# Two cross-attention stages: steps written out, the key split moved, and 64x64 tiles for scores and row maxima in the masked one

## The chip, the cores and the metric

The kernel runs on one core of one Trainium2 chip. The metric is the device time of one execution in microseconds; the time before is the median of three runs.

## What is computed

Four transformer layers on x (16 batches, 256 rows, 128 columns), each an attention and a feed-forward part added to x. The change touches the attention of layers 0 and 3 alone, which is cross attention with 16 heads of 8 columns over a context of 1601 rows; layer 3 has a mask. Cut to that:

```python
x = x + _L0_xattn_ref(_layernorm(x, axis=-1), ctx_1024, ctx_1024, ...)
...
x = x + _L3_xattn_ref(_layernorm(x, axis=-1), ctx_1024, ctx_1024, mask_Bx1xSxS2_ik1, ...)

q = split_heads(query @ Wq.T + bq)
k = split_heads(key @ Wk.T + bk)
v = split_heads(value @ Wv.T + bv)
attn = jnp.einsum('bhqd,bhkd->bhqk', q, k) * hd ** (-0.5)
attn = jnp.where(mask == 0, jnp.float32(-1000000000.0), attn)
p = jax.nn.softmax(attn, axis=-1)
out = jnp.einsum('bhqk,bhkd->bhqd', p, v)
```

## The kernel before

`cross_attention_layer` (L3101) writes the queries of all batches to DRAM as six bf16 terms and calls `attention_stage` (L486), once for layer 0 and once, with `masked`, for layer 3. Each engine there runs its own list of **steps** i = -2 to 16. In step i the scores, exponentials and products of batch i are made (flag `exp`), the row maxima of batch i + 1 (`top`), the key projection of batch i + 2 (`prep`), and the rest of batch i - 1 (`fin`). `run_steps` (L448) writes out steps -2, -1, 0 and 13 to 16 and puts steps 1 to 12 into a loop of six rounds with two steps each. In the loop, waits compare with a register that is worked out before (`own_wait`, L68, also raises a semaphore `passed`).

A step has 52 **slots** (`NSLOT`): four quads of heads times 13 tiles of up to 128 keys; the last tile has 65 keys. PE (`emit`, L931) does in a slot, in this order: in layer 3 the mask (`hide`, L849: four matmuls of 64x64 tiles by 512 columns with a unit matrix, which put 0 or -2^100 into two PSUM banks g = 0, 1); the scores (`score`, L837: for e = 0, 1 and g = 0, 1 one matmul, 50 rows from row group g by 256 columns); a pair of row-maximum matmuls (`top_scores`, L880); where `SHARED` has an entry for the slot, a projection or a transpose; the product of the slot before (`product`, L868); and, in 12 of the 52 slots, a second pair of row-maximum matmuls (64 pairs in all). The three banks of `ring_ps` go around in this order, and `free_bank` (L826) waits for the exponential, or the copy, that last read a bank. ACT makes the two exponentials of a slot (L688); DVE takes row maxima out of `mx_ps`, in layer 3 with the mask `MB` added (L753).

The maxima go back to the scores by way of DRAM: `load_max` (L569) on SP stores them to `mrow` and loads them into two rows of `QE`. Keys: ACT adds the bias to the projected keys (L704), POOL splits them into three bf16 parts (L668 to L674), SP stores the parts as six terms (L604) and loads them into `K6` pair by pair (`load_half`, L560). On SP the stores, `load_half` and `load_max` of a step follow each other.

In layer 3 POOL also makes the masks with `convert` (L619): first the transposed one of batch i + 1 (`MT` in three pieces, and `MTS`, the same with its two halves of rows exchanged by DMA), then the query-major one of batch i + 2 (`MB`, two pieces, through the same buffer `mask_in`), and only then the key split.

Of the kernel before, what the change touches and what calls it, by code (L numbers as in the profile page):

```python
# [11 lines left out]
ALU = mybir.AluOpType  # L12
AX = mybir.AxisListType

P = 128
B, S, D = 16, 256, 128
# [6 lines left out]
KT = (S2 + P - 1) // P  # L23
# [373 lines left out]
class Step:  # L397
# [30 lines left out]
    def previous(self):  # L428

        if self.i.r is None and self.i.c - 1 in FLAGS:  # L430
            return Step(self.i - 1, 1 - self.u, **FLAGS[self.i.c - 1])
        return Step(self.i - 1, 1 - self.u)
# [15 lines left out]
def run_steps(engine, emit):  # L448

    def at(i):  # L450
        return Count(None, 0, i)

    for i in (-2, -1, 0):
        emit(Step(at(i), i % 2, **FLAGS[i]))
    with engine.Fori(0, 6) as r:
        for v in range(2):
            emit(Step(Count(r, 2, 1 + v), (1 + v) % 2))
    emit(Step(at(13), 1))
    for i in (14, 15, 16):
        emit(Step(at(i), i % 2, **FLAGS[i]))  # L460
# [25 lines left out]
def attention_stage(nc, stage, A, R, w, qs, ks, mrow, masked):  # L486
    SCALE = float(HD) ** -0.5
    X = R["X"]
    with Scope(nc, stage) as sc:
# [124 lines left out]
        def _(pool):  # L614
# [7 lines left out]
            def emit(s):  # L622
                if masked and s.top:
# [4 lines left out]
                    for n in range(3):  # L628
# [16 lines left out]
                        if n < 2:  # L645
                            own_wait(pool, mt_done, b * 3 + n + 1, passed)
                            for g in range(2):
                                pool.dma_start(MTS[1 - s.u][64 - 64 * g:128 - 64 * g, 6 * n:6 * n + 6, :],
                                               MT[1 - s.u][64 * g:64 * g + 64, 6 * n:6 * n + 6, :])\
                                    .then_inc(mts_loaded, 16)  # L650
                if masked and s.prep:
# [10 lines left out]
                if s.prep:  # L662
                    b = s.i + 2
                    if masked:
                        own_wait(pool, mb_done, b * 2 + 2, passed)
                    own_wait(pool, done["k"], count("k", 3, b), passed)
                    own_wait(pool, ks_stored, b * (16 * NTERM), passed)
                    nc.gpsimd.tensor_copy(kpart[0][:, :], k32[:, :]).then_inc(split, 1)  # L668
                    own_wait(pool, split, b * 4 + 1, passed)
                    nc.gpsimd.tensor_tensor(k32[:, :], k32[:, :], kpart[0][:, :], ALU.subtract).then_inc(split, 1)  # L670
                    own_wait(pool, split, b * 4 + 2, passed)
                    nc.gpsimd.tensor_copy(kpart[1][:, :], k32[:, :]).then_inc(split, 1)
                    own_wait(pool, split, b * 4 + 3, passed)
                    nc.gpsimd.tensor_tensor(kpart[2][:, :], k32[:, :], kpart[1][:, :], ALU.subtract).then_inc(split, 1)  # L674
# [147 lines left out]
        def _(pe):  # L822
# [14 lines left out]
            def score(s, slot, g, e):  # L837
# [4 lines left out]
                last = nc.tensor.matmul(bank(slot, "s", g)[0:rows, e * S:(e + 1) * S],  # L842
                                        K6[s.u][part, pair, t * P:t * P + rows],
# [2385 lines left out]
```

## Time and profile before

| | us |
|---|---|
| median of 3 runs (6389.32 to 6403.9) | 6397.09 |
| the profiled execution's own time | 6410.33 |
| its span, first to last instruction | 6408.7 |
| PE matmul busy | 4963.8 |
| DVE busy | 3694.8 |
| ACT busy | 3045.3 |
| POOL busy | 1352.5 |

The span is shared by eight stages, of which the two cross-attention stages are the changed ones. Busy shares over the whole span mix these stages; the stages are read by themselves below. Names of tiles begin with L for a layer whose number is left out, so that `L_at_ring` is the ring of banks of layer 0 or 3 alike.

### The profile page before, as it was taken

What the parts mean: (1) busy time and instruction counts of PE and PEld (TensorE: products, weight loads), DVE (VectorE), ACT (ScalarE), POOL (GpSimd) and SP (SyncE); (2) the same over time, 40 slices, a digit from 0 to 9 for tenths busy, and PEclk for the clock granted to TensorE, in tenths of its full rate; (3) what the DMA queues carried; (4) which work ended last, traced back from release to release, by engine and by line L of the source; (5) the groups of instructions that cost most, each with busy time, mean ns of one, the idle gap of its engine ahead of it and who ended that gap; (6) DMA issues with size and microseconds to landing.
All of it is one profiled execution on the core that took longest, in us unless ns stands there. A gap on an engine that the chain in (4) does not pass through costs nothing. (4 is left out here: it accounts for less than half of the span.)

```text
span 6408.7 us, 132065 instructions
## 1 busy us (share of the span) xinstructions
PE 4963.8 (77%) x43784; PEld 2704.8 (42%) x43784; DVE 3694.8 (58%) x10243; ACT 3045.3 (48%) x5808; POOL 1352.5 (21%) x912
## 2 busy tenths in 40 slices
PE   3898999965777569999976497343898889889956
PEld 1333333323444259989875365231232323333324
DVE  5887888847566434444441233125676667667638
ACT  1777777872333223333332244111465556566654
POOL 1111111102333110000006200333343424343202
PEclk7999999987677679999987798675899889999976
DMA  3433334401000142222214221224434443444200
GB/s 104 97 84 79 79 79 83 79 2 36 16 20 15 26 112 67 66 67 64 69 44 129 63 72 46 71 61 121 108 102 102 103 92 87 109 103 100 56 4 13
DMA packets 350472, 453.77 MB, mean 71 GB/s; under 512 B 31112, under 2 KB 269872, under 8 KB 349824
## 3 DMA queue, kind: packets, MB, share of 16 engines
q1 hardware_dynamic: 323984, 355.24, 23.6%
q0 software_dynamic: 25856, 90.29, 5.0%
q8 instruction: 375, 6.14, 0.4%
q14 instruction: 257, 2.11, 0.1%
HBM read 308.79 MB, written 124.05 MB: 68 GB/s over the span
## 5 line engine op out<-in xcount | busy, mean ns | idle before, releaser
L688 ACT ACTIVATE L_at_E<-L_at_ring 128x512 f32<-128x512 f32 (+1 forms) x3328 | 1805.0, 594 | 895.3 <-PE L_at_ring L842 845.9
L753 DVE CUSTOM_DVE_ANT_0 L_at_junk<-L_at_mx,L_at_MB 128x401 bf16<-128x401 f32 x2048 | 1064.4, 573 | 522.1 <-PE L_at_mx L891 508.9
L758 DVE TENSOR_REDUCE L_at_mpart<-L_at_mx 128x2 f32<-128x802 f32 x1024 | 967.9, 989 | 212.1 <-PE L_at_mx L891 203.2
L875 PE MATMUL L_at_o<-L_at_E,L_at_V 128*9 128x256 f32 x13312 | 1058.8, 391 | 12.4 <-issue 5.1
L891 PE MATMUL L_at_mx<-L_at_K,L_at_QE 48*128 48x401 bf16 x4096 | 753.3, 351 | 161.8 <-DMA L_at_QE<-L_qs 81.4
L2875 PE MATMUL L_at_c_ps<-L_at_band,L_at_A 128*128 128x129 f32 x6144 | 741.5, 277 | 16.7 <-issue 15.3
L842 PE MATMUL L_at_ring<-L_at_QE,L_at_K 50*128 50x256 bf16 (+1 forms) x6656 | 670.1, 280 | 84.7 <-issue 37.4
L2875 PEld LDWEIGHTS L_at_c_ps<-L_at_band,L_at_A 128*128 128x128 f32 x6144 | 713.9, 193 | 39.8 <-issue 19.3
L3028 DVE CUSTOM_DVE_ANT_0 L_at_E<-L_at_c_ps,L_at_neg 128x256 f32<-128x256 f32 x512 | 197.4, 422 | 482.1 <-PE L_at_c_ps L2875 482.1
L842 PEld LDWEIGHTS L_at_ring<-L_at_QE,L_at_K 50*128 50x128 bf16 (+1 forms) x6656 | 212.4, 96 | 612.2 <-ACT L_at_E L688 314.5
L862 PE MATMUL L_at_ring<-L_at_MT,identb 64*64 64x512 bf16 x1536 | 320.9, 406 | 146.6 <-ACT L_at_E L688 46.6
L2980 ACT ACTIVATE L_at_ET<-L_at_t_ps 128x512 f32<-128x512 f32 x256 | 152.9, 597 | 581.3 <-PE L_at_t_ps L2888 581.3
L891 PEld LDWEIGHTS L_at_mx<-L_at_K,L_at_QE 48*128 48x128 bf16 x4096 | 221.2, 96 | 458.5 <-issue 273.7
L875 PEld LDWEIGHTS L_at_o<-L_at_E,L_at_V 128*9 128x9 f32 x13312 | 199.0, 89 | 454.1 <-issue 298.9
L862 PE MATMUL L_at_ring<-L_at_MTS,identb 64*64 64x512 bf16 x1536 | 320.9, 415 | 0.0
L862 PEld LDWEIGHTS L_at_ring<-L_at_MT,identb 64*64 64x64 bf16 x1536 | 96.3, 104 | 468.3 <-issue 361.4
L620 POOL TENSOR_SCALAR L_at_MT<-L_at_mask_in 128x1536 bf16<-128x1536 int32 (+1 forms) x48 | 189.4, 3946 | 343.4 <-DMA L_at_mask_in<-in_maskT_dram 343.4
L668 POOL CAST L_at_kpart<-L_at_k 128x1601 bf16<-128x1601 f32 x32 | 48.7, 1522 | 1004.0 <-ACT L_at_k L704 995.9
L2972 ACT ACTIVATE L_at_E<-L_at_E,L_at_negm 128x256 f32<-128x256 f32 x512 | 230.8, 499 | 42.4 <-DVE L_at_negm L3033 36.6
L620 POOL TENSOR_SCALAR L_at_MB<-L_at_mask_in 128x1601 bf16<-128x1601 int32 x32 | 180.0, 5625 | 146.1 <-DMA L_at_mask_in<-in_mask_dram 136.8
L2584 DVE SCALAR_TENSOR_TENSOR L_hk_pre<-L_hk_pre,L_hk_mv,L_hk_hg 128x256 f32<-128x256 f32 (+1 forms) x208 | 202.7, 1048 | 0.0
L2390 PE MATMUL L_hk_h_ps<-L_hk_hw,L_hk_ctxT 128*128 128x256 f32 (+1 forms) x416 | 129.3, 458 | 87.5 <-DVE L_hk_pre L2553 70.5
(442 smaller groups left out, 6793.6 us busy)
## 6 DMA issues: line engine op xcount, KB each, us to landing
L_ks<-L_at_kpart SPq DMA_DIRECT2D x192, 400.2 KB, 4.3
L_at_K<-L_ks SPq DMA_DIRECT2D x128, 600.4 KB, 9.6
L_at_band<-L_taps SPq DMA_DIRECT2D x128, 390.0 KB, 3.5
L_at_ctx<-in_ctxT_dram SPq DMA_DIRECT2D x32, 800.5 KB, 4.5
L_at_mask_in<-in_mask_dram POOLq DMA_DIRECT2D x32, 800.5 KB, 4.7
L_at_mask_in<-in_maskT_dram POOLq DMA_DIRECT2D x32, 768.0 KB, 9.3
L_hk_ctxT<-in_ctxT_dram SPq DMA_DIRECT2D x16, 800.5 KB, 4.4
L2a_at_ctxT<-in_ctxT_dram SPq DMA_DIRECT2D x16, 800.5 KB, 6.2
```

The costliest lines, as they stand in the source:

```text
L620: nc.gpsimd.tensor_scalar(dst, cols[0:rows], 0.0, -BIG, ALU.is_equal, ALU.mult).then_inc(sem, 1)
L688: nc.scalar.activation(E[slot % NE_BUF][0:rows, g, :, :], bank(slot, "s", g)[0:rows, :].rearrange("p (e q) -> p e q", e=2), ACT.Exp, scale ...
L753: nc.vector.tensor_tensor_reduce(out=junk[:, 2 * (k % 2) + g, :], in0=mx_ps[k % 2][:, g, 0:CH], in1=MB[1 - s.u][:, qt, at:at + CH], scale= ...
L758: nc.vector.tensor_reduce(mpart[:, p // HALF, :, col, j], mx_ps[k % 2][:, :, 0:CH], axis=AX.X, op=ALU.max).then_inc(top_done, 1)
L842: last = nc.tensor.matmul(bank(slot, "s", g)[0:rows, e * S:(e + 1) * S], K6[s.u][part, pair, t * P:t * P + rows], QE[s.u][part, pair, :], ...
L862: nc.tensor.matmul(bank(slot, "s", g)[keys, :].rearrange("p (e q) -> p e q", e=2), R["identb"][rows, rows], (MTS if g else MT)[s.u][rows, ...
L875: last = nc.tensor.matmul(o_ps[32 * k:32 * k + HD + 1, 0:S], V[u][0:rows, t, 4 * quad + k, :], E[slot % NE_BUF][0:rows, k % 2, k // 2, :], ...
L891: last = nc.tensor.matmul(mx_ps[k % 2][:, g, 0:CH], QE[1 - s.u][part, p, qt * P:(qt + 1) * P], K6[1 - s.u][part, p, at:at + CH], start=Tru ...
L2584: last = nc.vector.scalar_tensor_tensor(out=pre[u][0:rows, t, :], in0=pre[u][0:rows, t, :], scalar=mv[u][0:rows, t, 0:1], in1=hg[0:rows, : ...
L2875: last = nc.tensor.matmul(out, A0[j % 2][:, g, k, q * P + a:q * P + a + P], band[j % NSLOTS][:, g, a, first_col:first_col + P + 1], start= ...
L2972: last = nc.scalar.activation(E[h % 2][:, q, :], E[h % 2][:, q, :], ACT.Exp, bias=negm[:, h % 2, q:q + 1])
L3028: nc.vector.tensor_tensor_reduce(out=E[h % 2][:, q, :], in0=c_ps[h % 2][:, q, :], in1=neg[:, q, :], scale=1.0, scalar=-3.0e38, op0=ALU.add ...
```

## The change

1. `run_steps` loses its loop: the nineteen steps are all written out, and waits compare with constants.
2. On POOL, in layer 3, the four instructions of the key split come ahead of the query-major mask of the same step and no longer wait for it.
3. In layer 3 each score matmul of a whole key tile becomes two, for keys 0 to 63 and 64 to 127, at tile positions (64g, 0) and (64g, 64). A row-maximum matmul becomes two in the same way, by queries.
4. In layer 3 the mask's four matmuls take their rows from row group g, the group that the scores of bank g use, so that each 64x64 tile stands at the same place as the score's.

```diff
@@ Step.previous
-        if self.i.r is None and self.i.c - 1 in FLAGS:
-            return Step(self.i - 1, 1 - self.u, **FLAGS[self.i.c - 1])
-        return Step(self.i - 1, 1 - self.u)
+        return Step(self.i - 1, 1 - self.u, **FLAGS.get(self.i.c - 1, {}))
@@ run_steps
-    for i in (-2, -1, 0):
-        emit(Step(at(i), i % 2, **FLAGS[i]))
-    with engine.Fori(0, 6) as r:
-        for v in range(2):
-            emit(Step(Count(r, 2, 1 + v), (1 + v) % 2))
-    emit(Step(at(13), 1))
-    for i in (14, 15, 16):
-        emit(Step(at(i), i % 2, **FLAGS[i]))
+    for i in range(FIRST, B + 1):
+        emit(Step(at(i), i % 2, **FLAGS.get(i, {})))
@@ gpsimd, emit
+                if s.prep:
+                    b = s.i + 2
+                    own_wait(pool, done["k"], count("k", 3, b), passed)
+                    own_wait(pool, ks_stored, b * (16 * NTERM), passed)
+                    nc.gpsimd.tensor_copy(kpart[0][:, :], k32[:, :]).then_inc(split, 1)
...
                 if masked and s.prep:
...
                         convert(MB[s.u][:, n, :], mask_in, P, mb_done)
-                if s.prep:
-                    b = s.i + 2
-                    if masked:
-                        own_wait(pool, mb_done, b * 2 + 2, passed)
-                    own_wait(pool, done["k"], count("k", 3, b), passed)
-                    own_wait(pool, ks_stored, b * (16 * NTERM), passed)
-                    nc.gpsimd.tensor_copy(kpart[0][:, :], k32[:, :]).then_inc(split, 1)
...
@@ tensor, score
-                last = nc.tensor.matmul(bank(slot, "s", g)[0:rows, e * S:(e + 1) * S],
-                                        K6[s.u][part, pair, t * P:t * P + rows],
-                                        QE[s.u][part, pair, :], start=(e == 0 and not masked), stop=(e == 1),
-                                        skip_group_check=True, tile_position=(64 * g, 0))
+                for side in range(2 if masked and t < KT - 1 else 1):
+                    keys = slice(64 * side, 64 * side + 64) if masked and t < KT - 1 else slice(0, rows)
+                    last = nc.tensor.matmul(bank(slot, "s", g)[keys, e * S:(e + 1) * S],
+                                            K6[s.u][part, pair, t * P + keys.start:t * P + keys.stop],
+                                            QE[s.u][part, pair, :], start=(e == 0 and not masked), stop=(e == 1),
+                                            skip_group_check=True, tile_position=(64 * g, 64 * side))
@@ tensor, hide
-                    rows = slice(64 * (side ^ g), 64 * (side ^ g) + 64)
+                    rows = slice(64 * g, 64 * g + 64)
...
-                                     (MTS if g else MT)[s.u][rows, t, :].unsqueeze(1).broadcast_to([64, 2, S]),
+                                     (MT if side == g else MTS)[s.u][rows, t, :].unsqueeze(1).broadcast_to([64, 2, S]),
@@ tensor, top_scores
+                    for side in range(2):
+                        rows = slice(64 * side, 64 * side + 64)
+                        last = nc.tensor.matmul(mx_ps[k % 2][rows, g, 0:CH],
+                                                QE[1 - s.u][part, p, qt * P + 64 * side:qt * P + 64 * side + 64],
+                                                K6[1 - s.u][part, p, at:at + CH], start=True, stop=True,
+                                                tile_position=(64 * g, 64 * side))
```

On PE, a slot of layer 3 in a looped step stood so before (L862 is the mask, L842 the scores, L891 the row maxima, L875 the product of the slot before; REGISTER_ALU works out what a wait compares with):

```order
L862 MATMUL L_at_ring<-L_at_MT,identb 64x512 x2
L862 MATMUL L_at_ring<-L_at_MTS,identb 64x512 x2
L842 MATMUL L_at_ring<-L_at_QE,L_at_K 128x256 x4
L65 REGISTER_ALU
L891 MATMUL L_at_mx<-L_at_K,L_at_QE 128x401
L65 REGISTER_ALU
L891 MATMUL L_at_mx<-L_at_K,L_at_QE 128x401
L65 REGISTER_ALU
L875 MATMUL L_at_o<-L_at_E,L_at_V 9x256 x4
```

The same slot in the changed kernel, where those lines are L854, L834, L890 and L867:

```order
L854 MATMUL L_at_ring<-L_at_MT,identb 64x512
L854 MATMUL L_at_ring<-L_at_MTS,identb 64x512 x2
L854 MATMUL L_at_ring<-L_at_MT,identb 64x512
L834 MATMUL L_at_ring<-L_at_QE,L_at_K 64x256 x8
L890 MATMUL L_at_mx<-L_at_K,L_at_QE 64x401 x4
L867 MATMUL L_at_o<-L_at_E,L_at_V 9x256 x4
```

The register instructions are gone, scores and row maxima are twice as many and half as tall, and the order of the kinds has stayed.

On POOL, the second half of a layer 3 step stood so before (MT is the transposed mask, MB the query-major one, kpart and k the key split; here a written-out step):

```order
L642 DMA L_at_mask_in<-in_maskT_dram 65x256
L620 TENSOR_SCALAR L_at_MT<-L_at_mask_in 65x256
L659 DMA L_at_mask_in<-in_mask_dram 128x1601
L620 TENSOR_SCALAR L_at_MB<-L_at_mask_in 128x1601
L659 DMA L_at_mask_in<-in_mask_dram 128x1601
L620 TENSOR_SCALAR L_at_MB<-L_at_mask_in 128x1601
L668 CAST L_at_kpart<-L_at_k 128x1601
L670 TENSOR_TENSOR L_at_k<-L_at_k,L_at_kpart 128x1601
L672 CAST L_at_kpart<-L_at_k 128x1601
L674 TENSOR_TENSOR L_at_kpart<-L_at_k,L_at_kpart 128x1601
```

And in the changed kernel:

```order
L634 DMA L_at_mask_in<-in_maskT_dram 65x256
L612 TENSOR_SCALAR L_at_MT<-L_at_mask_in 65x256
L647 CAST L_at_kpart<-L_at_k 128x1601
L649 TENSOR_TENSOR L_at_k<-L_at_k,L_at_kpart 128x1601
L651 CAST L_at_kpart<-L_at_k 128x1601
L653 TENSOR_TENSOR L_at_kpart<-L_at_k,L_at_kpart 128x1601
L662 DMA L_at_mask_in<-in_mask_dram 128x1601
L612 TENSOR_SCALAR L_at_MB<-L_at_mask_in 128x1601
L662 DMA L_at_mask_in<-in_mask_dram 128x1601
L612 TENSOR_SCALAR L_at_MB<-L_at_mask_in 128x1601
```

The split has moved ahead of two loads and two conversions; nothing else on POOL has changed its place.

## Rows read from the trace of the kernel before

**Rows 1.** The page: span; engines' busy us, share, instructions; instruction queue.

```profile
span 6408.7 us, 132065 instructions
...
PE 4963.8 (77%) x43784; PEld 2704.8 (42%) x43784; DVE 3694.8 (58%) x10243; ACT 3045.3 (48%) x5808; POOL 1352.5 (21%) x912
...
q8 instruction: 375, 6.14, 0.4%
```

**Rows 2.** The page's costliest groups: busy us, mean ns | idle before.

```profile
L688 ACT ACTIVATE L_at_E<-L_at_ring 128x512 f32<-128x512 f32 (+1 forms) x3328 | 1805.0, 594 | 895.3 <-PE L_at_ring L842 845.9
L753 DVE CUSTOM_DVE_ANT_0 L_at_junk<-L_at_mx,L_at_MB 128x401 bf16<-128x401 f32 x2048 | 1064.4, 573 | 522.1 <-PE L_at_mx L891 508.9
...
L875 PE MATMUL L_at_o<-L_at_E,L_at_V 128*9 128x256 f32 x13312 | 1058.8, 391 | 12.4 <-issue 5.1
...
L842 PEld LDWEIGHTS L_at_ring<-L_at_QE,L_at_K 50*128 50x128 bf16 (+1 forms) x6656 | 212.4, 96 | 612.2 <-ACT L_at_E L688 314.5
...
L862 PEld LDWEIGHTS L_at_ring<-L_at_MT,identb 64*64 64x64 bf16 x1536 | 96.3, 104 | 468.3 <-issue 361.4
```

**Rows 3.** Busy time by stretch: start:end, length, engines (x instructions), granted clock, DMA.

```profile
256.40:1190.80 934.40, 859.63 (x9628) 304.70 (x9625) 769.59 (x985) 739.87 (x1406) 114.14 (x48) 0.97 0.39 81
1190.80:1264.50 73.70, 70.29 (x806) 26.34 (x802) 64.04 (x83) 61.88 (x118) 9.51 (x4) 1.00 0.38 74
4625.00:5884.50 1259.50, 1113.90 (x12026) 393.95 (x12024) 861.85 (x3288) 743.20 (x1404) 460.64 (x216) 0.94 0.42 100
5884.50:5977.10 92.60, 88.49 (x1004) 31.35 (x1002) 72.13 (x274) 62.07 (x118) 38.38 (x18) 1.00 0.46 103
5977.10:6076.20 99.10, 87.90 (x996) 30.46 (x994) 71.41 (x274) 59.89 (x113) 16.38 (x10) 0.95 0.20 41
```

**Rows 4.** Waits of PE, layer 3's looped steps: total us, times, longest.

```profile
PE L_at_ring L862 <- issue: 41.0, 12, 3.9
PE L_at_mx L891 <- issue: 36.6, 5, 7.9
```

**Rows 5.** Waits of PE, layer 0's looped steps.

```profile
PE L_at_ring L842 <- issue: 33.8, 5, 7.5
```

**Rows 6.** Timeline, plain slot, layer 3, step 13: start us, us, work, [idle].

```profile
5958.70 0.40 PE L862 MATMUL L_at_ring<-L_at_MT,identb 64*64 64x512 bf16 x2
...
5959.05 0.39 PE L842 MATMUL L_at_ring<-L_at_QE,L_at_K 50*128 50x256 bf16 x4
5959.17 0.10 PEld L891 LDWEIGHTS L_at_mx<-L_at_K,L_at_QE 48*128 48x128 bf16 x2
5959.27 0.34 PE L891 MATMUL L_at_mx<-L_at_K,L_at_QE 48*128 48x401 bf16 x2
...
5959.47 1.08 ACT L688 ACTIVATE L_at_E<-L_at_ring 128x512 f32<-128x512 f32 x2
...
5959.54 0.62 PE L875 MATMUL L_at_o<-L_at_E,L_at_V 128*9 128x256 f32 x8
...
5960.21 0.40 PE L862 MATMUL L_at_ring<-L_at_MT,identb 64*64 64x512 bf16 x2
```

**Rows 7.** Timeline of POOL, layer 3, step 13.

```profile
5922.38 1.08 POOL L620 TENSOR_SCALAR L_at_MT<-L_at_mask_in 65x256 bf16<-65x256 int32 x1 [2.43 <-DMA L_at_mask_in<-in_maskT_dram]
...
5947.19 1.52 POOL L668 CAST L_at_kpart<-L_at_k 128x1601 bf16<-128x1601 f32 x1
...
5953.71 3.23 POOL L674 TENSOR_TENSOR L_at_kpart<-L_at_k,L_at_kpart 128x1601 bf16<-128x1601 f32 x1
```

**Rows 8.** Timeline of SP, layer 3, steps 13 and 14.

```profile
5968.20 0.42 SPq L574 DMA_DIRECT2D L_mrow<-L_at_mlo  x1
5978.43 0.53 SPq L581 DMA_DIRECT2D L_at_QE<-L_mrow  x2
```

**Rows 9.** Timeline of PE, layer 3, start of step 14.

```profile
5984.18 0.64 PE L862 MATMUL L_at_ring<-L_at_MT,identb 64*64 64x512 bf16 x2 [6.14 <-DMA L_at_QE<-L_mrow]
```

**Rows 10.** Timeline of PE, layer 3, start of step 0.

```profile
4531.00 0.63 PE L862 MATMUL L_at_ring<-L_at_MT,identb 64*64 64x512 bf16 x2 [16.11 <-DMA L_at_QE<-L_mrow]
```

More of the change, by code:

```diff
@@ L650, in emit @@
                                     .then_inc(mts_loaded, 16)
+                if s.prep:
[3 more added lines that the diff above has]
+                    nc.gpsimd.tensor_copy(kpart[0][:, :], k32[:, :]).then_inc(split, 1)
+                    own_wait(pool, split, b * 4 + 1, passed)
+                    nc.gpsimd.tensor_tensor(k32[:, :], k32[:, :], kpart[0][:, :], ALU.subtract).then_inc(split, 1)
+                    own_wait(pool, split, b * 4 + 2, passed)
+                    nc.gpsimd.tensor_copy(kpart[1][:, :], k32[:, :]).then_inc(split, 1)
+                    own_wait(pool, split, b * 4 + 3, passed)
+                    nc.gpsimd.tensor_tensor(kpart[2][:, :], k32[:, :], kpart[1][:, :], ALU.subtract).then_inc(split, 1)
                 if masked and s.prep:
@@ L661, in emit @@
                         convert(MB[s.u][:, n, :], mask_in, P, mb_done)
-                if s.prep:
-                    b = s.i + 2
-                    if masked:
-                        own_wait(pool, mb_done, b * 2 + 2, passed)
-                    own_wait(pool, done["k"], count("k", 3, b), passed)
-                    own_wait(pool, ks_stored, b * (16 * NTERM), passed)
-                    nc.gpsimd.tensor_copy(kpart[0][:, :], k32[:, :]).then_inc(split, 1)
[L669 to L674, printed above, removed]
             run_steps(pool, emit)
@@ L890, in top_scores @@
                     part = slice(64 * g, 64 * g + HD * NTERM)
-                    last = nc.tensor.matmul(mx_ps[k % 2][:, g, 0:CH], QE[1 - s.u][part, p, qt * P:(qt + 1) * P],
-                                            K6[1 - s.u][part, p, at:at + CH], start=True, stop=True,
-                                            tile_position=(64 * g, 0))
+                    if not masked:
+                        last = nc.tensor.matmul(mx_ps[k % 2][:, g, 0:CH], QE[1 - s.u][part, p, qt * P:(qt + 1) * P],
+                                                K6[1 - s.u][part, p, at:at + CH], start=True, stop=True,
+                                                tile_position=(64 * g, 0))
+                        continue
+                    for side in range(2):
+                        rows = slice(64 * side, 64 * side + 64)
+                        last = nc.tensor.matmul(mx_ps[k % 2][rows, g, 0:CH],
+                                                QE[1 - s.u][part, p, qt * P + 64 * side:qt * P + 64 * side + 64],
+                                                K6[1 - s.u][part, p, at:at + CH], start=True, stop=True,
+                                                tile_position=(64 * g, 64 * side))
                 last.then_inc(top_full, 1)
```

## The prediction, made before the changed kernel ran

> **What bounds the kernel now.** I read the profile in this order: the page, the busy time by stretch, PE's waits in the looped steps, the timeline of one slot, and the timelines of POOL, SP and PE at step borders. The run shown has a span of 6408.7 us [rows 1]. Its own time is 6410.3, 13.2 above the median of 6397.1; sums are made against 6410.3 and then lowered by 13.2.
>
> Only the two cross-attention stages change. In layer 0 the twelve looped steps take 934.40 us, 77.87 each, while step 13, the same work written out, takes 73.70. In layer 3 it is 1259.50, or 104.96 each, against 92.60 [rows 3]. So the kernel already holds the straight-line form, beside the loop.
>
> Where does the loop lose this? In layer 0, PE sits idle five times, 33.8 us in all, before a score "for issue", that is for nothing the trace shows [rows 5]; five is the number of times a loop of six rounds jumps back. Layer 3 has 36.6 us in 5 such waits before row-maximum matmuls, and 41.0 us in 12 before the mask matmuls [rows 4]. Instructions come by a DMA queue of their own, 375 packets for 2 x 43784 matmuls and weight loads, some 233 each [rows 1]. I read the waits as PE out of instructions: after each jump back, and also where a packet queues behind the data DMAs of a step's start. The clock pays as well: granted 0.94 in layer 3's loop, 1.00 in step 13 [rows 3].
>
> Inside a plain slot of layer 3 the chain is: mask matmuls 5958.70, scores 5959.05, exponential 5959.47, next mask matmuls 5960.21: 1.51 us [rows 6]. The next mask waits for the first exponential of the slot (0.594 us [rows 2]), since there are three banks. VectorE, 72.13 busy in step 13's 92.60 us, has room; so has ScalarE with 62.07 [rows 3].
>
> **The change part by part, layer 0.** The loop goes: 12 x (77.87 - 73.70) = 50.0 us. A written-out step still draws instruction packets while its loads run; I keep 4 us for that, about the longest mid-loop wait. Gain 46.
>
> **Layer 3, loop.** 12 x (104.96 - 92.60) = 148.3 us. The waits of rows 4 are 77.6 of it; the rest is register arithmetic before waits and the half clock after idling.
>
> **Layer 3, tiles.** Between the scores' start and the row maxima's lie 0.22 us (5959.05 to 5959.27), two rounds of 256 columns at full clock, in which the second round's and the maxima's weight loads begin while the first streams. The mask's 512 columns are as many, but the scores start 0.35 us after the mask: about 0.12 us goes to the passage from 64x64 tiles to 64x128 [rows 6]. After the change mask, scores and row maxima all use 64x64 tiles, and that passage disappears from the chain. Four tiles with 256 columns, twice, should stream as long as two tiles did before: the mask's own four matmuls of 512 columns are through in 0.40 us [rows 6]. 48 of a step's 52 slots (the last key tile is not split) x 0.12 x 16 steps = 92 us. Twelve slots per step hold a second pair of row maxima after the product; there PE itself is the limit, and the passage from maxima to the next mask goes too: 12 x 0.12 x 15 = 22. Together 114 us. Ends: 0 if the passage stays, 140 if 0.15 per slot is saved.
>
> Doubling scores and maxima doubles their weight loads, and these are not shorter: 104 ns for 64 columns of the mask, 96 for 128 of the scores [rows 2]. I cost them at nothing: in a stream they begin under the matmuls before (5959.17 inside the 0.39 us from 5959.05 [rows 6]). Without that cover two more rounds of some 0.1 us per slot would come back, 2 x 0.1 x 768 = 154 us, and the tiles would lose 40 us instead of gaining 114. The Trainium skill, "TensorEngine Tiling (Array Packing)", Restrictions, says that column tiling switches off the fast weight load; the two means agree with it, but not on whether the slower load is on the path: if it is, the time would be 6125 + 154 = 6279.
>
> **Layer 3, instructions.** A slot now issues 8 more score and 4 to 8 more maximum instructions: 48 x 8 + 64 x 4 = 640 on top of the 1004 + 1002 matmuls and loads of a step [rows 3], a third more. Packets are used up faster, so one that is late is missed sooner. Step 13 shows no such wait; the looped steps show one of 41.0/12 = 3.4 us each [rows 4]. I take 4 us (a wait and some half clock) in 13 steps: -52. Ends: 0, and two per step, -104.
>
> **Layer 3, keys.** The split now follows the transposed mask (done at 5923.5 in step 13) instead of the two query-major conversions, behind which it stood from 5947.19 to 5956.94 [rows 7]: nearly 24 us of mask loads and conversions are no longer ahead of it. Its followers on SP are key stores, key loads and the row-maximum rows, stored at 5968.20 and reloaded at 5978.43 [rows 8]. That reload is late for step 14: PE waits 6.14 us for it [rows 9]. At 98 us a step it was in time; at 92 it is not, and at 88 it would be later still, in every step. Some 20 us earlier, it is in time everywhere. What is late next is the query-major mask, ending some 75 us into a step of 88: in time. Its two loads now run beside key stores and loads; I count that among the late packets. Gain in step 14: 6.5 (99.10 to 92.60 [rows 3]). At the start of layer 3 PE waits 16.11 us for the same reload [rows 10]; the transposed mask still comes ahead there, so I take 10, between 0 and 16.
>
> **Sum.** 46 + 148 + 114 - 52 + 6.5 + 10 = 273 (272.5): 6410.3 - 273 = 6137, and on the scale of the median 6124, rounded to 6125. Own range of this case: 6080 to 6185, from half to one and a half times each unsure term.
>
> **Rivals.** (a) *No late packets.* Straight code fetches ahead, and all 52 + 4 us are saved: 6125 - 56 = 6069. For it: step 13 with 88.49 us of PE in 92.60 [rows 3]. Against it: the 12 waits of rows 4, most without a jump before them. The Trainium skill, "Runtime: NRT & Kernel Launch", Instruction fetch mechanics, says that long code is streamed in blocks, the crossing mostly hidden, and that a taken branch breaks the prefetch; by that rule this case holds. Chance 0.15.
>
> (b) *The tiles give nothing*, because the passage stays or weight loads eat it: 6125 + 114 = 6239. For it: twice the loads at no shorter time [rows 2]. Chance 0.14. If the split did not come earlier after all (it also waits for the last key projection), 13 waits of 6 us would be added, 6205; the order of POOL's instructions makes that unlikely, and it lies within this case's time.
>
> (c) *Slower: the two halves of one row group run one after the other.* If a second side's weights load only when the first side's 256 columns are through, a slot's scores take four times (0.11 + 0.10) = 0.84 us instead of 0.22, 0.62 more: 0.62 x 768 slots = 476 us, and 6125 + 476 = 6601. It decides from 273/768 = 0.36 us lost per slot. For it: the new order puts both sides of a group next to each other. Against it: the product's eight matmuls, all on the same 128 rows, last 0.62 us together with a mean of 391 ns for one [rows 2, 6], so column tiles over the same rows overlap. The Trainium skill, "TensorE: Matmul & The Clock Gate", Part 3, The mechanism, says that weight loads overlap running matmuls only where the row group differs; by it this case would hold. The product's rows disagree, and I follow them. Chance 0.05.
>
> **The numbers.** Forecast 0.66, (a) 0.15, (b) 0.14, (c) 0.05. The range 6050 to 6245 holds the first three nearly whole, and leaves out (c) and tails of the others. A difference of 0.2%, 13 us, is about what can be told from none; faster 0.94, same 0.01, slower 0.05.
>
> **What would show it.** Layer 0: every step near 73.7 us and no PE waits "for issue" of 7 us. Layer 3: plain slots of 1.40 us instead of 1.51, scores 0.23 us behind the mask; steps 1 to 13 of 85 to 92 us; no wait for the row-maximum rows at a step's start; PE idle "for issue" of 0 to 5 us near the loads of a step's start. Wrong if plain slots stay at 1.5 or grow, if steps exceed 95 us, or if the query-major mask is what row maxima wait for.

## The result and the profile after

The changed kernel takes **6205.22 us** (median of 4 runs, 6191.49 to 6213.89), the kernel before 6400.49 (4 runs, 6389.32 to 6413.84): ratio 0.9692, 95% interval 0.9665 to 0.9719. The forecast was 6125, the range 6050 to 6245. So direction and range held, and the size was missed: 195 us instead of 272.

The page after, span and engines with busy us, share and instructions:

```profile
span 6207.0 us, 130164 instructions
...
PE 4881.9 (79%) x48777; PEld 2796.5 (45%) x48904; DVE 3694.7 (60%) x10243; ACT 3051.9 (49%) x5808; POOL 1352.7 (22%) x912
...
q8 instruction: 379, 6.21, 0.4%
```

PE has about 5000 matmuls and 5100 weight loads more than before [rows 1], and is 82 us less busy. Most of that lies in the tiles and not in the clock: an undisturbed step of layer 3 keeps PE busy for 88.52 us with the old tiles and 83.62 with the new ones, both at clock 1.00 (experiments 7 and 4).

Where the 201.7 us between the two profiled spans (6408.7, 6207.0) came from, with stage borders read off the two timelines:

| stage | before | after | measured | predicted |
|---|---|---|---|---|
| to the end of layer 0's feed-forward | 1479.0 | 1437.2 | -41.8 | -46 |
| layers 1 and 2, layer 3's projections | 2901.3 | 2907.0 | +5.7 | 0 |
| layer 3's cross attention | 1789.3 | 1624.6 | -164.7 | -226.5 |
| the rest | 239.1 | 238.2 | -0.9 | 0 |

Busy time by stretch after, in the columns of [rows 3]. The stretches are layer 0's steps 1 to 12, layer 3's steps 1 to 12, and of these steps 7 (disturbed) and 8 (clean):

```profile
262.70:1147.90 885.20, 844.46 (x9626) 315.59 (x9624) 769.00 (x985) 743.63 (x1405) 114.24 (x48) 1.00 0.41 85
4575.20:5693.90 1118.70, 1043.50 (x15868) 440.72 (x15864) 858.35 (x3289) 745.86 (x1405) 459.12 (x215) 0.96 0.48 112
5129.10:5226.00 96.90, 88.21 (x1326) 36.82 (x1322) 72.46 (x275) 62.14 (x118) 38.33 (x18) 0.95 0.47 108
5226.00:5314.00 88.00, 84.65 (x1326) 36.25 (x1322) 70.87 (x275) 62.05 (x117) 38.33 (x18) 1.00 0.50 118
```

Layer 0 is what the prediction said: 885.20/12 = 73.77 per step, clock 1.00. Layer 3's steps 1 to 12, looped before, went from 104.96 to 1118.70/12 = 93.2. The clean step of 88.0 lies within the 85 to 92 us that the prediction gave; the mean does not, because steps like the one of 96.9 lie between. Five of steps 1 to 13 are longer than 95 us (95.1 to 98.5, each from its first exponential to that of the next step), which the prediction had named as a sign that it was wrong.

PE's waits after, in layer 3's steps 1 to 12 (total us, times, longest):

```profile
PE L_at_ring L834 <- issue: 19.6, 10, 4.3
...
PE L_at_mx L890 <- issue: 10.7, 4, 3.7
PE L_at_ring L854 <- issue: 9.1, 3, 4.3
```

The waits of 7 us after a jump back [rows 4] are gone, and shorter waits "for issue" have stayed: 39.4 us in 17. No wait for the row maxima's reload (L_mrow) is left in these steps. One slot of step 8 in the changed kernel and the mask of the next, PE's timeline (start us, us):

```profile
5231.39 0.40 PE L854 MATMUL L_at_ring<-L_at_MTS,identb 64*64 64x512 bf16 x2
...
5231.60 0.41 PE L834 MATMUL L_at_ring<-L_at_QE,L_at_K 50*64 50x256 bf16 x8
5231.82 0.37 PE L890 MATMUL L_at_mx<-L_at_K,L_at_QE 48*64 48x401 bf16 x4
...
5232.86 0.38 PE L854 MATMUL L_at_ring<-L_at_MTS,identb 64*64 64x512 bf16 x2
```

Scores start 0.21 us behind the mask (0.35 before [rows 6]), and the row maxima 0.22 behind the scores, as before, although both are now twice as many instructions. This slot, with two pairs of row maxima, takes 1.47 us; plain slots of a clean step take 1.40 (1.51 before).

### The profile page after: what moved, and what is told of

Read it like the earlier page. It is cut to its first block and busy times, and to the rows that moved or that the text cites. A ratio compares the mean times of both kernels' runs of the same rounds, so it can differ in the third digit from the quotient of the medians.

```text
span 6207.0 us, 130164 instructions
## 1 busy us (share of the span) xinstructions
PE 4881.9 (79%) x48777; PEld 2796.5 (45%) x48904; DVE 3694.7 (60%) x10243; ACT 3051.9 (49%) x5808; POOL 1352.7 (22%) x912
## 5 line engine op out<-in xcount | busy, mean ns | idle before, releaser
L867 PE MATMUL L_at_o<-L_at_E,L_at_V 128*9 128x256 f32 x13312 | 1051.7, 388 | 9.7 <-issue 2.4
L834 PE MATMUL L_at_ring<-L_at_QE,L_at_K 50*64 50x256 bf16 (+2 forms) x9728 | 679.7, 275 | 68.8 <-issue 23.7
L834 PEld LDWEIGHTS L_at_ring<-L_at_QE,L_at_K 50*64 50x64 bf16 (+2 forms) x9728 | 337.2, 105 | 475.9 <-ACT L_at_E L678 245.6
L890 PE MATMUL L_at_mx<-L_at_K,L_at_QE 48*64 48x401 bf16 x4096 | 426.0, 361 | 72.9 <-DMA L_at_QE<-L_qs 43.3
L884 PE MATMUL L_at_mx<-L_at_K,L_at_QE 48*128 48x401 bf16 x2048 | 363.6, 347 | 64.0 <-DMA L_at_QE<-L_qs 30.5
L867 PEld LDWEIGHTS L_at_o<-L_at_E,L_at_V 128*9 128x9 f32 x13312 | 199.8, 88 | 433.9 <-issue 263.8
L854 PE MATMUL L_at_ring<-L_at_MT,identb 64*64 64x512 bf16 x1536 | 321.0, 397 | 58.6 <-ACT L_at_E L678 34.4
L854 PE MATMUL L_at_ring<-L_at_MTS,identb 64*64 64x512 bf16 x1536 | 315.3, 405 | 6.3 <-issue 6.3
L854 PEld LDWEIGHTS L_at_ring<-L_at_MT,identb 64*64 64x64 bf16 x1536 | 104.4, 104 | 340.1 <-ACT L_at_E L678 234.9
L890 PEld LDWEIGHTS L_at_mx<-L_at_K,L_at_QE 48*64 48x64 bf16 x4096 | 154.3, 108 | 223.2 <-issue 143.7
L884 PEld LDWEIGHTS L_at_mx<-L_at_K,L_at_QE 48*128 48x128 bf16 x2048 | 105.7, 94 | 220.2 <-issue 117.7
```

The lines of the kernel that those rows point to most:

```text
L834: last = nc.tensor.matmul(bank(slot, "s", g)[keys, e * S:(e + 1) * S], K6[s.u][part, pair, t * P + keys.start:t * P + keys.stop], QE[s.u][ ...
L854: nc.tensor.matmul(bank(slot, "s", g)[keys, :].rearrange("p (e q) -> p e q", e=2), R["identb"][rows, rows], (MT if side == g else MTS)[s.u ...
L867: last = nc.tensor.matmul(o_ps[32 * k:32 * k + HD + 1, 0:S], V[u][0:rows, t, 4 * quad + k, :], E[slot % NE_BUF][0:rows, k % 2, k // 2, :], ...
L884: last = nc.tensor.matmul(mx_ps[k % 2][:, g, 0:CH], QE[1 - s.u][part, p, qt * P:(qt + 1) * P], K6[1 - s.u][part, p, at:at + CH], start=Tru ...
L890: last = nc.tensor.matmul(mx_ps[k % 2][rows, g, 0:CH], QE[1 - s.u][part, p, qt * P + 64 * side:qt * P + 64 * side + 64], K6[1 - s.u][part, ...
```

## The experiments

Each ratio is to runs of the kernel before that were made beside the experiment on the same chip. Their median was 6400 us beside the changed kernel, 6416 beside experiments 1, 3 and 4, 6411 beside 2, 7 and 8, and 6403 beside 5 and 6, so a difference of medians between two of these groups can be off by some 15 us; the table behind experiment 8 has each price by the ratios, and from layer 3 alone, too. Where a number of layer 3's steps is given, a step goes from its first exponential to that of the next step.

**1. Only the steps written out.** The kernel before with `run_steps` of the changed one (the first two hunks of the diff), nothing else.

> The kernel before with its steps written out and nothing else. Theory (the three parts are separate, and the row-maximum rows come too late once steps are short): layer 0 gains its full 45 us; in layer 3 no PE wait of 7 us after a jump back is left, but PE waits 5 to 10 us for the row-maximum rows at the start of nearly every step, so that steps take 97 to 100 us and the run about 6290 us. Rival 1 (the loop alone explains the gain, that wait is rare): steps of 93 us, about 6215 us. Rival 2 (writing out brings late instruction packets everywhere): over 6330 us.

6286.79 us (6272.38 to 6300.83), ratio 0.9797 (0.9765 to 0.9829). The number came out and the reason did not. In steps 1 to 14 (91.5 to 100.4 us each) PE hardly waits for the reload or for issue (2.7 us). PE's waits, steps 1 to 14:

```profile
PE L_at_ring L854 <- DVEq L792: 15.6, 10, 2.2
PE L_at_mx L883 <- DVE L_at_mpart L745: 11.0, 9, 2.4
```

VectorE is late there, though a written-out step leaves it idle for a fifth of the time [rows 3]. The timeline at one of these places, VectorE's, POOL's and PE's rows that matter:

```profile
5203.15 5.38 POOL L612 TENSOR_SCALAR L_at_MT<-L_at_mask_in 128x1536 bf16<-128x1536 int32 x1 [12.90 <-DMA L_at_mask_in<-in_maskT_dram]
...
5203.30 0.42 DVE L776 TENSOR_TENSOR L_at_xo<-L_at_ring,x 128x256 f32<-128x256 f32 x1
...
5203.75 3.75 DVE L779 TENSOR_TENSOR x<-L_at_xo,L_at_bo 128x256 f32<-128x256 f32 x1
...
5207.43 0.56 DVE L745 CUSTOM_DVE_ANT_0 L_at_junk<-L_at_mx,L_at_MB 128x401 bf16<-128x401 f32 x1
...
5208.06 0.34 PE L883 MATMUL L_at_mx<-L_at_K,L_at_QE 48*128 48x401 bf16 x1 [2.28 <-DVE L_at_mpart L745]
```

Two additions of the same size: the one that reads a PSUM bank (L776, `L_at_ring`) takes 0.42 us, the one that reads SBUF alone (L779) takes 3.75, inside GpSimd's mask conversion, and ends 1.03 us before it; the masked maxima, which read PSUM, run beside the same conversion in their usual 0.57. In this run 15 such instructions (L779, and L790, a cast from SBUF to SBUF) take 1.6 to 3.9 us, each beside a conversion or a 3.2 us key sum on GpSimd, and PE's waits follow them. The Trainium skill, "SBUF — State Buffer", Who interferes with whom, states it: a VectorE instruction with two SBUF inputs contends with a GpSimd instruction that reads SBUF, and one in a two-port mode, which a cast can enter, contends with GpSimd, too; there whichever issues first has the shared ports for its whole instruction. The rows agree: the held casts each end 0.07 or 0.08 us behind the GpSimd instruction beside them, and the held additions, which are of the first kind, 1.03 us before theirs does (GpSimd's spans in a profile are rough). The prediction has no term for such a hold.

**2. The same with short mask conversions.** Experiment 1, with GpSimd's two conversions of 128x1536 per step in pieces:

```diff
-                        convert(dst, into, rows, mt_done)
                         if n < 2:
+                            for t in range(5):
+                                nc.gpsimd.tensor_scalar(dst[:, t, :], into[:, t, :], 0.0, -BIG, ALU.is_equal, ALU.mult)
+                            convert(dst[:, 5, :], into[:, 5, :], rows, mt_done)
+                        else:
+                            convert(dst, into, rows, mt_done)
```

> The run that only writes the steps out (6286.79 us), with GpSimd's two conversions of the transposed mask of 128x1536 done in six pieces of 128x256 each. There, 15 VectorE instructions that read and write SBUF alone took 1.6 to 3.9 us instead of 0.2 to 0.4, eleven of them while a 5.4 us conversion ran, four during a 3.2 us sum of keys; each was followed by a PE wait of 1.1 to 2.4 us and a stretch at half clock. Theory: a VectorE instruction of that kind waits until GpSimd's instruction ends; with pieces of about 1 us the eleven shrink to 1 us or less, and about half of the 64 us by which layer 3's steps 1 to 14 exceed 91.7 goes: 6250 to 6260. Rival: the stretched instructions are a sign of something else (late packets of VectorE or PE) and pieces change nothing: 6280 to 6295.

6278.85 us (6239.72 to 6294.33), ratio 0.9793 (0.9767 to 0.9819): by the time, the rival. By the trace, the theory as to the cause: the cast's mean falls from 870 to 390 ns and the addition's from 1541 to 425, in steps 1 to 14. Experiment 1, then this one (busy us, mean ns):

```profile
L790 DVE CAST L_at_mlo<-L_at_mrest 16x128 bf16<-16x128 f32 x28 | 24.4, 870 | 1.0
L779 DVE TENSOR_TENSOR x<-L_at_xo,L_at_bo 128x256 f32<-128x256 f32 x14 | 21.6, 1541 | 0.5
```

```profile
L795 DVE CAST L_at_mlo<-L_at_mrest 16x128 bf16<-16x128 f32 x29 | 11.3, 390 | 1.0
L784 DVE TENSOR_TENSOR x<-L_at_xo,L_at_bo 128x256 f32<-128x256 f32 x15 | 6.4, 425 | 0.5
```

And PE's waits here, steps 1 to 14:

```profile
PE L_at_ring L859 <- DMA L_at_QE<-L_mrow: 31.8, 7, 6.5
...
PE L_at_ring L859 <- DVEq L797: 2.3, 4, 0.8
```

With VectorE in time, PE waits for the row maxima's reload instead, in every second step. The wait that the prediction named was there, covered by another one of the same size: here VectorE's is taken away and the reload's shows; in the first kernel of experiment 3 the reload's is taken away and VectorE's stays.

**3. The key split alone, on and off.** The written-out steps with the early split (the GpSimd hunk), old tiles; and the changed kernel with the split back behind the query-major mask.

> Steps written out and the key split moved, but scores and row maxima in 64x128 tiles as before. Theory (the 64x64 tiles save 5 to 6 us per step of layer 3 and pay most of it back in late instruction packets, because a step uses up packets a third faster): steps of layer 3 of 92.6 to 94 us with few PE waits for issue, about 6215 us, within 15 us of the changed kernel. Rival (the tiles are worth their 86 us in full and the late packets would be there without them): 6270 to 6290 us.

> The changed kernel with the key split back behind the query-major mask. Theory (a step cannot be shorter than the way from the split over key stores, key loads and row-maximum rows): PE waits for the row-maximum rows at the start of each step of layer 3, steps of 97 to 100 us whatever the tiles, about 6285 us, near the kernel with the steps written out alone. Rival (the split's place is worth only the start of layer 3 and one step): about 6220 us.

6240.07 us (6235.93 to 6253.99, ratio 0.9725, 0.9699 to 0.9751) and 6274.13 (6269.71 to 6276.33, ratio 0.9779, 0.9754 to 0.9805). So the early split is worth 6286.79 - 6240.07 = 47 us with the old tiles and 6274.13 - 6205.22 = 69 with the new, where the prediction had 16.5; layer 3 alone was 42 and 45 us longer, and 22 of the 69 stand in layer 1's history stage, which no edit touches. The tiles, on top of split and written-out steps, bring 35 (6240.07 to 6205.22), but 21 by the ratios and 20 in layer 3 alone, where the prediction had 114 less the late packets' 52.

The time of the first kernel lies between its theory and its rival. Its steps 1 to 14 take 91.7 to 98.8 us, and over all of layer 3 PE waits 18 us for VectorE and next to nothing for issue:

```profile
PE L_at_o L865 <- issue: 0.8, 2, 0.6
```

The changed kernel, with the same loads, waits 47.6 us for issue in layer 3, and the second kernel 51.4. So straight code alone does not run PE dry behind these loads; straight code with a third more instructions does. That second kernel came near the time of its theory, but not by the wait that the theory named. With the late split, PE's waits over all of layer 3:

```profile
PE L_at_ring L836 <- issue: 24.3, 9, 4.9
PE L_at_ring L856 <- DMA L_at_QE<-L_mrow: 19.8, 2, 14.7
PE L_at_ring L856 <- DVEq L792: 17.6, 11, 2.6
```

Besides the 14.7 us at the start of layer 3, one wait for the reload shows (5.1): the losses by issue and by VectorE keep its steps 1 to 14 at 90 to 101 us.

**4. Late instructions: the loads in turn.** The changed kernel, in which SP issues each of a half's four loads of keys and queries only when the one before has landed:

```diff
                     sp.dma_start(K6[u][rows, pairs, :], ...).then_inc(kq_loaded[u][half], 16)
+                    wait(sp, kq_loaded[u][half], b.half() * (16 * NDMA) + (32 * g + 16))
...
                     sp.dma_start(QE[u][rows, pairs, :], q_src).then_inc(kq_loaded[u][half], 16)
+                    if g == 0:
+                        wait(sp, kq_loaded[u][half], b.half() * (16 * NDMA) + 32)
```

> The changed kernel, but SP issues each key or query load only when the one before has landed, so that an instruction packet finds a short queue. Theory (PE's waits for issue in layer 3 are instruction packets that queue behind these loads): most of the 15 waits of 2 to 4 us and the half clock after them are gone, steps of layer 3 of 87 to 90 us, about 6150 us. Rival (the waits come from the rate at which packets are used up, or from the mask loads on POOL's queue): waits unchanged, 6195 to 6215 us, or slower if the loads now come too late.

**6113.57 us** (6109.09 to 6139.56), ratio 0.9544 (0.9511 to 0.9576): faster than both kernels. Steps 1 to 12 of layer 3 and one step, then PE's waits in those twelve:

```profile
4573.70:5610.50 1036.80, 1006.47 (x15868) 435.24 (x15864) 841.00 (x3289) 745.25 (x1404) 458.77 (x215) 1.00 0.49 121
4746.30:4832.20 85.90, 83.62 (x1326) 36.19 (x1322) 70.01 (x275) 62.08 (x117) 38.32 (x18) 1.00 0.49 122
```

```profile
PE L_at_ring L837 <- issue: 2.9, 6, 0.7
PE L_at_ring L857 <- issue: 0.4, 1, 0.4
```

1118.70 us became 1036.80, and the 39.4 us of waits for issue became 3.3. What the waits are can be seen in the changed kernel at 4862 us, where PE stands 3.74 us:

```profile
4866.30 0.55 PE L890 MATMUL L_at_mx<-L_at_K,L_at_QE 48*64 48x401 bf16 x4 [3.74 <-issue]
```

Its transfers from 4847.5 to 4863.5 (the busy share in 40 slices, in tenths; kind: packets, MB, share; issues with KB and us to landing), and for comparison those from 5231.5 to 5247.5, where it does not stand:

```profile
DMA  0000000000007587999999999899998999799998
...
q1 hardware_dynamic: 654, 1.34, 58.0%
q0 software_dynamic: 95, 0.39, 12.7%
q14 instruction: 1, 0.01, 0.1%
...
L_at_K<-L_ks SPq DMA_DIRECT2D x2, 600.4 KB, 9.4
L_at_mask_in<-in_maskT_dram POOLq DMA_DIRECT2D x1, 768.0 KB, 14.8
```

```profile
DMA  9999998999998952110000000009957943899960
...
q8 instruction: 2, 0.03, 1.1%
```

In 15 us of the first stretch PE issues 242 matmuls and 234 weight loads, and in all of it not one packet of PE's instruction queue starts. That queue is q8: its packets go with PE's instructions from kernel to kernel, 339 for 87441 matmuls and weight loads in experiment 1 and 379 for 97681 in the changed kernel, while those of q14 do not. A packet feeds 97681/379 = 258 PE instructions, some 8 us at this pace, so the next one falls due where keys, queries and the mask keep all engines 90% busy; 476 instructions without one leave PE dry. The next packet starts at 4863.65, 16.35 us after the last, and PE goes on 2.65 us later; the 2.8 us in between:

```profile
q8 instruction: 1, 0.02, 2.6%
```

So it is with the others: each of the 16 longest of the 17 waits ends 2.4 to 3.2 us after a packet of q8 has started, and that packet came 9 to 17 us after the one before it. In the second stretch shown there is room, and two packets pass. At 11 of the 17 waits, those of 1.7 us and more but one, PE runs for a while at the lower of its two clocks (1.2 GHz), here for 6.8 us (the clock stands third from the end):

```profile
4864.20:4871.00 6.80, 4.70 (x40) 1.87 (x40) 2.77 (x10) 1.09 (x2) 3.96 (x1) 0.50 0.15 43
```

The Trainium skill, "Runtime: NRT & Kernel Launch", Instruction fetch mechanics, says of long straight code that crossing a block is mostly hidden; here it is hidden where the transfers leave room or PE's instructions are fewer (experiment 3), and not where neither holds.

**5. Which part of that gain is VectorE's?** In experiment 4 no VectorE instruction of steps 1 to 15 is held over 1 us either. So the changed kernel, with the short conversions of experiment 2.

> The changed kernel (6205.22 us) with GpSimd's two conversions of the transposed mask in six pieces of 128x256 each. It splits the 100 us by which layer 3's steps are longer there than with loads in turn (1478.7 against 1378.0): how much is VectorE held up by GpSimd, how much PE out of instructions? In layer 3 ten VectorE instructions of 1.1 to 3.4 us stand beside conversions, and PE waits behind them some 11 us in all; 18 waits for issue make 46.5 us. Theory: the two are separate; the held instructions shrink to 1.2 us or less, the waits for issue stay at 40 to 50 us, and 10 to 25 us go: 6180 to 6195. Rival 1: the waits for issue go too, so they came from GpSimd's conversions and not from the load queue: about 6115. Rival 2: no change, 6200 to 6210, because the held instructions are hidden or another wait takes their place.

6202.44 us (6186.26 to 6213.69), ratio 0.9690 (0.9666 to 0.9714): by the time the second rival, by the trace the theory. In the trace the held instructions are gone, down to two of 1.2 us, and PE's waits for issue have stayed, 46.8 us over layer 3 (43.1 in the same three groups of the changed kernel):

```profile
PE L_at_ring L839 <- issue: 20.1, 10, 3.8
PE L_at_mx L895 <- issue: 13.4, 5, 4.0
PE L_at_ring L859 <- issue: 13.3, 5, 4.3
```

Layer 3's sixteen steps take 1458.2 us in this trace, 1478.7 in the changed kernel's and 1378.0 in experiment 4's. By the traces, 20 of the 100 us are VectorE's and 80 PE's missing instructions; the medians, 2.8 us apart with runs that spread over 22 to 27, cannot confirm the 20, and the traced run here is the fastest of its five. That the larger part is the instructions' is shown; the smaller part is open.

**6. The early split where nothing else disturbs.** Experiment 4 with the late split of experiment 3.

> Loads in turn (6113.57 us, steps of 85.9 us), with the keys split behind the query-major mask as in the kernel before. It prices the early split where nothing else disturbs. With the late split and loads not in turn the time was 6274.13, and hardly any wait for the row maxima's reload showed, since each step was long enough for it; in the run with mask pieces, at 93 to 99 us a step, that wait came in every second step, 1.6 to 6.5 us. Theory: without the other losses the reload is late in nearly every step, by 5 to 10 us, and at the start of layer 3 by 11 to 15 more: 6113 + 13 x 6 + 12 = about 6205. Rival: the early split only kept GpSimd's work clear of VectorE's, and nothing more than the start of layer 3 is lost: 6125 to 6135.

6213.33 us (6191.37 to 6223.0), ratio 0.9689 (0.9663 to 0.9715): 100 us above experiment 4, about as the theory said. PE's waits in layer 3:

```profile
PE L_at_ring L859 <- DMA L_at_QE<-L_mrow: 48.9, 7, 9.5
```

Six waits of 6.7 to 9.5 us stand at steps' starts, with half clock behind them: not one in nearly every step, as expected, but dearer ones in every second or third, presumably because the long step that each makes lets the next reload come in time. In layer 3 alone the late split costs 42, 45 and 114 us where the step with the early one is 94, 93 and 86 us long.

**7. The tiles where nothing else disturbs.** The first kernel of 3 (old tiles), with loads in turn; and experiment 4 with the row maxima alone back in 64x128.

> Steps written out and keys split early, scores and row maxima in the old 64x128 tiles (6240.07 us), now with the K and QE loads issued in turn. It prices the tiles where nothing else disturbs. In the run without turns, layer 3's steps were 91.7 to 98.8 us, and what they had over 91.7 (34 us in 14 steps) came with 13 VectorE instructions that took 1.2 to 4.1 us instead of 0.2 to 0.4, each while GpSimd converted a mask or summed keys. Theory: with turns all steps are 91.7 to 92 us, no such stretched instructions are left, 6240 - 34 = about 6206, and the tiles are worth 6206 - 6113 = 93 us, not the 114 of the prediction. Rival: loads in turn save what they save by late instruction packets alone; this kernel had no PE waits for issue, so it stays at 6235 to 6245, and the tiles would seem to be worth 125.

> The run with loads in turn (6113.57 us, plain slots 1.40 us, slots with two row maxima 1.46), with layer 3's row maxima back in 64x128 tiles; mask and scores stay in 64x64. It asks which part of the tiles' gain the maxima carry. Theory: a plain slot hangs on the chain mask, scores, exponential, next mask, and the maxima lie beside it; so plain slots stay at 1.40 to 1.42, only the 12 slots per step with two row maxima grow from 1.46 to about 1.6, and with the slots of shared work the step grows by 2 to 3 us: 6113 + 16 x 2.2 = about 6150. Rival: PE's own stream is the bound of every slot and each passage between tile shapes costs it 0.11 us; then plain slots go back to 1.51, steps to 91 or 92, and the time to about 6200. Second rival: only the scores matter, 6113 to 6120.

6194.03 us (6170.82 to 6205.51, ratio 0.9666, 0.9643 to 0.9688) and 6151.76 (6149.27 to 6156.08, ratio 0.9601, 0.9585 to 0.9616). One undisturbed step of each:

```profile
4668.60:4760.10 91.50, 88.52 (x1004) 31.31 (x1002) 70.72 (x277) 62.07 (x118) 38.30 (x18) 1.00 0.47 114
```

```profile
4772.10:4860.20 88.10, 87.23 (x1196) 33.27 (x1194) 70.36 (x275) 62.18 (x118) 38.31 (x18) 1.00 0.47 118
```

91.50, 88.10, 85.90: the scores' tiles give 3.4 us a step, the row maxima's 2.2, all tiles 6194.03 - 6113.57 = 80 us. The forecast for the maxima (38 us, expected 35 or so) came out in the time, but partly by luck: layer 3 alone was 28.5 us longer, and 13.5 us stand in layer 1's history stage, which the edit does not touch. With tall maxima a plain slot stays at 1.40, since it waits for its exponential and the maxima lie beside that; a slot with two pairs goes from 1.47 back to 1.66. Slots with a projection keep their old length, too. So scores' and maxima's tiles pay in different slots. One slot with a key projection, from its mask to the next mask, with the old tiles and with the new ones:

```profile
4692.37 0.40 PE L855 MATMUL L_at_ring<-L_at_MT,identb 64*64 64x512 bf16 x2
...
4694.62 0.40 PE L855 MATMUL L_at_ring<-L_at_MT,identb 64*64 64x512 bf16 x2
```

```profile
4768.67 0.40 PE L857 MATMUL L_at_ring<-L_at_MTS,identb 64*64 64x512 bf16 x2
...
4770.82 0.40 PE L857 MATMUL L_at_ring<-L_at_MTS,identb 64*64 64x512 bf16 x2
```

The loads in turn gave the kernel with old tiles 46 us (6240.07 to 6194.03; 38 by the ratios, 40 in layer 3 alone), although PE had waited 0.8 us for issue in it, so the rival of that run fell and its theory (6206) was nearer. What has gone with them is VectorE's part: 13 held instructions of 1.2 to 4.1 us, and none over 1 us now. So the loads in turn act in two ways, and in the second even where no instruction is late; why they end the holds was not looked into.

**8. The loop, with loads in turn.** The kernel before, SP's waits as in 4.

> The kernel before, with its loop, and only the K and QE loads issued in turn. Theory of late instruction packets behind the data loads: the 12 waits for issue of 3.4 us before mask matmuls (41.0 us) vanish with the half clock behind them, the five long ones after jumps back (36.6 us in layer 3, 33.8 in layer 0) shrink by a third or so; layer 3's loop goes from 105 to about 99 us a step, 6410 - 70 = about 6330. Rival: the waits are the jump's own, whatever the queues hold: 6395 to 6415.

6359.56 us (6352.97 to 6386.5), ratio 0.9935 (0.9915 to 0.9955): 52 us by the medians, not 80, and 52 in layer 3 alone. PE's waits in its looped steps of layer 3, to be held against [rows 4]:

```profile
PE L_at_mx L894 <- issue: 23.7, 5, 5.4
PE L_at_ring L865 <- issue: 16.3, 5, 3.4
PE L_at_ring L865 <- DVEq L803: 6.6, 2, 5.3
...
PE L_at_ring L865 <- DMA L_at_QE<-L_mrow: 3.6, 2, 2.2
```

What is left, five and five, stands in pairs at the five jumps back; the seven other waits before mask matmuls are gone. So both readings had a part: of the 77.6 us before, 40.0 stay at the jumps with the loads in turn. Of the other 37.6, which went with the loads in turn, some 23 were the seven waits, and some 15 lengthened the ten at the jumps. Part of the gain goes to the last two waits shown. The new tiles inside the loop were not tried.

**The prices side by side**, in us: by the medians, by the ratios (their difference times 6400), and by the length of layer 3's cross attention in the traces (first to last instruction, one execution each). Where the three differ, the last is the one that holds nothing of the stages that no edit touches.

| what is priced (the two kernels, by experiment) | medians | ratios | layer 3 |
|---|---|---|---|
| early split, old tiles (1, first of 3) | 47 | 46 | 42 |
| early split, new tiles (second of 3, changed) | 69 | 56 | 45 |
| early split, loads in turn (6, 4) | 100 | 93 | 114 |
| new tiles, loads all at once (first of 3, changed) | 35 | 21 | 20 |
| new tiles, loads in turn (first of 7, 4) | 80 | 78 | 81 |
| maxima's tiles alone (second of 7, 4) | 38 | 36 | 28.5 |
| loads in turn, new tiles (changed, 4) | 92 | 95 | 101 |
| loads in turn, old tiles (first of 3, first of 7) | 46 | 38 | 40 |

## Why the prediction was right, and where it was off

**Layer 0, loop: right.** 41.8 us of the 46; steps of 73.77, and no wait "for issue" above 1.2 us in steps 1 to 12.

**Layer 3, loop: right for a step that nothing disturbs.** A written-out step with old tiles and nothing in its way takes 91.5 us (experiment 7), not the 92.60 that step 13 showed. But a step only gets there with the early split and with VectorE's instructions not held, and the prediction took step 13, one sample, for all: written out alone, steps 1 to 13 took 91.5 to 100.4 us, and layer 3 was 103 us shorter (experiment 1), not 148. The register arithmetic that the prediction put beside the waits shows as well: a plain slot takes 1.59 us in the loop (median of steps 1 to 12) and 1.51 in step 13, some 2 us a step over all slots.

**Layer 3, tiles: the mechanism right, the size off.** Measured 80 us, predicted 114, ends 0 and 140. Plain slots came out as forecast (1.51 to 1.40), and slots with a projection or a transpose gain as much (2.25 to 2.15 in the one shown). What failed is mostly the price of the second pair. By the medians of steps 1 to 12 in experiments 7 and 4, from each mask to the next, the 24 plain slots of a step gain 2.6 us, the 16 with shared work 1.6, and the eight whole slots with two pairs 1.5 (1.66 to 1.48 each, 0.18, where 0.24 was forecast); the four slots of the last key tile, which also hold two pairs, lose 0.2 where a gain of 0.5 was counted. That is 5.6 us a step where 7.2 were forecast, and experiment 4's steps lie on average 0.5 us above its undisturbed one. Rival (c), halves of a row group in series, fell: scores start 0.21 us behind the mask and take 0.22.

**Layer 3, late packets: the term that failed most.** 4 us in 13 steps, 52 us, was taken; against experiment 4 the sixteen steps lose 100.7, by the traces some 80 of it to missing instructions. The sentence "I take 4 us (a wait and some half clock)" held one wait per step; 17 waits in twelve steps are more, and their mean of 2.3 us is less, but 11 of them come with a stretch at the lower clock: step 7 has a clock of 0.95 over its 96.9 us. The 80 lie about midway between the 52 and the upper end of 104. That the third more instructions are what brings these waits was in the prediction's reasoning, and experiment 3 bears it out (0.8 us against 47.6). The rest, some 20 by the traces, is VectorE held by GpSimd, which no term had.

**Keys: the gain at the start right, the rest too low.** The start of layer 3 was 11.5 us shorter (10 predicted; from its first instruction to the first mask). For the steps the prediction wrote that the reload would be late "in every step", and then paid the early split only for step 14, because its other terms had taken the written-out step of 92.60 as given. Experiments 3 and 6 price the split at 42 to 114 us in layer 3 alone, more where the step is shorter. Most of its worth was thus in the terms for loop and tiles, which count on it.

**The sum for layer 3.** Forecast 226.5, measured 164.7, 62 less: tiles 114 - 80 = 34 less, late packets and held VectorE 100.7 - 52 = 49 more lost, the step of 91.5 instead of 92.6 about 13 better over twelve steps; 34 + 49 - 13 = 70, and the 8 between are not assigned. That the total still fell inside the range is partly luck: the terms for loop and tiles stood only because the early split, priced too low, held them up. Outside layer 3, layer 1, which the change does not touch, took 8 us longer in its convolution attention (1021.7 to 1029.8).

Rival (a), no late packets at 6069, did not come, but experiment 4, 6113.57 with a few waits on one queue, shows that most of it was within reach. Rival (b), tiles that give nothing, fell: they give 80 us undisturbed, and as built, behind the late instructions that they bring, 20 to 35.

## What to carry to other kernels

- Writing a loop out removes the jump's cost, and steps that are shorter uncover the next wait; price each wait at the new length of the step, not at the old one, and expect two waits of one size to cover each other.
- Look at the instruction queue as one more reader of the DMA engines: where several large loads are issued together, PE's instructions wait behind them, and the more so the more instructions a step has. Issuing the loads one after the other gave 92 us here.
- Where VectorE is late without being busy, look for a long GpSimd instruction beside one that reads SBUF alone.

## What the runs showed of the hardware that was not expected

- VectorE's addition of two 128x256 SBUF tiles takes 425 ns alone and, in the row shown, 3.75 us beside a 5.38 us conversion on GpSimd; six conversions of 128x256 in its place bring the mean back to 425.
- PE went through 476 instructions in 15 us without a packet of its instruction queue, while the DMA engines moved some 1.7 MB, and then stood 3.74 us; such waits ended 2.4 to 3.2 us after the next packet had started.
- Stages that no edit touches differ from kernel to kernel. Layer 1's history stage took 808 us before, 805 in the changed kernel, 826, 837 and 827 in the kernels of experiments 1 and 3, and 817 in experiment 4. No experiment looked into it, so the cause stays open; it is a reason to compare the changed stage as well as the medians.
